# Cross attention written out over its 32 units, with the weighted sums, the norm and the query split done per batch inside it, and queries and keys read in place

## The chip, the cores and the metric

The kernel runs on one NeuronCore of one Trainium2 chip. The metric is the device time of one execution in microseconds (us), as the median of several runs. A profiled execution gives the trace that is read below; TensorE is called PE there, VectorE DVE, ScalarE ACT, GpSimd POOL and SyncE SP.

## What is computed

Two layers run over x of shape 4 x 256 x 256 (four batches, 256 rows of 256 features), stored as 8 tiles of 128 rows, two per batch. Each layer has an attention part and a mixture of experts. Between the two layers stands a cross attention, which is the place of this change. It takes the normalised x as queries (32 heads of 8 features) and a context of 256 rows as keys and values (8 heads of 8 features, each shared by four query heads), and its result is added to x:

```
qh = q.reshape(B, S, KV, G, D).transpose(0, 2, 3, 1, 4)      # KV = 8, G = 4, D = 8
kh = k.reshape(B, S, KV, D).transpose(0, 2, 1, 3)
scores = jnp.einsum('bkgsd,bktd->bkgst', qh, kh) / scale
weights = jax.nn.softmax(scores, axis=-1)
out = jnp.einsum('bkgst,bktd->bkgsd', weights, vh)
```

What stands before it is the end of layer 0's experts, x = x + w0 * y0 + w1 * y1, where y0 and y1 are the outputs of the two experts that each row was sent to.

## The kernel before

The kernel is a row of phases, each a block in which every engine has its own stream, with a barrier of all engines between blocks: attention and experts of layer 0 (`front_phase`, `expert_phase`), the cross attention (`cross_phase`), then attention and experts of layer 1.

**End of the experts.** POOL writes each finished tile of 128 expert rows to DRAM by an indirect DMA (L1327). When the last has landed (semaphore `back`), SP loads the two planes y0 and y1 back in eight DMAs of two tiles each (L1310), DVE adds them to x with their weights (L1461, 32 instructions in the whole kernel, 16 here) and takes each tile's statistics (`tile_stats`, L124). Then comes the barrier.

**Start of the cross attention.** DVE makes mean and variance of the 8 tiles (L166), POOL the reciprocal root (`pow`, L157), DVE the normalised rows `xn` (L204, 8 tiles), in the class `Norm`. POOL then blanks columns of `xq` and `vals` (L1571 to L1574). `xq` is the query operand in bf16: each head has 64 columns, of which 48 hold its 8 features six times over, as high part three times, middle part twice and low part once, and three more hold the negated row maximum in three parts. `split_queries(b)` on DVE makes the parts of batch b: `high` (L1605), the remainder (L1607), `mid` (L1609) and the low part (L1611). ACT's `spread_queries(b)` copies `high` three times and `mid` twice into `xq` (L1673). SP's `fill` then copies the queries of two heads to `xslot` (L1549) and their keys from DRAM to `kslot` (L1551); PE reads these slots and not `xq`. After the first batch's slots SP issues `load_pieces`, five DMAs of 1 MB with layer 1's attention weights (L118).

**The units.** There are 32 units, one per batch and key head, and one step k per unit, in which each engine works at a fixed lag from the unit it names: PE transposes the queries of unit k+1 (plain) and of unit k-2 (shifted, with the maxima in it, L1726), ACT copies both from PSUM (`qt`, L1688), PE makes four raw scores of unit k (L1741), DVE takes their maxima (L1629, four instructions a unit), POOL splits these into three parts (L1585 to L1593), PE makes unit k-3's scores less the maximum (L1751), ACT their exponents (L1696), PE the output of a pair of units (L1779), ACT copies it (L1703), PE turns it back (L1763), and DVE divides and adds it to x (L1649 to L1657). Every second step DVE also copies values (L1639), and at a batch's last pair it takes the statistics of two tiles again. PSUM has two banks for raw scores, so PE makes a new one when DVE has finished the last but one.

`sweep` runs the steps: eight written out (`step(0, j)`), then a hardware loop over batches 1 to 3 with eight steps in its body, whose wait values and addresses come from registers, then eight written out. The splits of batches 1 to 3 all stand in the first eight steps, after the maxima of units 1, 2 and 3.

## Time and profile before

| | us |
|---|---|
| median of 3 runs (1280.28 to 1284.96) | 1280.38 |
| profiled execution | 1280.61 |
| its span, first to last instruction | 1278.8 |
| last expert DMA issued by POOL, to the first cross matmul on PE | 480.04 to 510.97 |
| 32 units and their ends | 510.97 to 652 |

All starts are in us from the span's start. A timeline row gives the start, the length, the engine, the line in the kernel, the operation, what is written and read, how many instructions are merged, and in brackets how long the engine was idle before it and what ended that. The page cuts the span into 40 slices of 32 us.

### The profile page before, as it was taken

How to read it: one execution, taken by the hardware profiler on the slowest of the kernel's cores; microseconds unless marked ns; L12 is line 12 of the kernel's file. 1: busy time of each engine (PE TensorE's matmuls, PEld its weight loads, DVE VectorE, ACT ScalarE, POOL GpSimd, SP SyncE). 2: the span in 40 equal slices, each digit the busy share in tenths (PEclk: the TensorE clock that was granted, in tenths of full speed). 3: DMA queues.
4: the chain of work that ended last, by engine and by line, in shares of the span. 5: the costliest groups of instructions: out<-in, count | busy, mean ns of one | idle time of the engine just before them, and what ended most of it. 6: DMA issues, size and time to landing. Idle time of an engine off the chain costs nothing. (4 is left out here: it accounts for less than half of the span.)

```text
span 1278.8 us, 22416 instructions
## 1 busy us (share of the span) xinstructions
PE 1091.6 (85%) x6440; PEld 757.4 (59%) x6440; DVE 702.9 (55%) x2492; ACT 630.4 (49%) x1801; POOL 399.5 (31%) x590
## 2 busy tenths in 40 slices
PE   3569999898399990699958999999995899999994
PEld 1558778797266550244436777777774566666652
DVE  5899988673224445788755647455553123332323
ACT  6235545454244330788866677676774342222221
POOL 4274555543200332332206344344353100000132
PEclk9989999999699995599979999999998899999997
DMA  9970000004271213511000000000014434040013
GB/s 326 296 198 2 1 18 1 18 25 191 63 310 52 104 66 106 203 63 49 25 0 2 1 2 19 2 2 18 2 36 196 145 149 198 1 193 5 17 46 131
DMA packets 44714, 104.89 MB, mean 82 GB/s; under 512 B 3456, under 2 KB 38080, under 8 KB 41920
## 3 DMA queue, kind: packets, MB, share of 16 engines
q1 hardware_dynamic: 40864, 93.33, 20.8%
q0 software_dynamic: 3744, 10.24, 2.3%
q8 instruction: 54, 0.88, 0.3%
q14 instruction: 52, 0.43, 0.1%
HBM read 67.03 MB, written 32.33 MB: 78 GB/s over the span
## 5 line engine op out<-in xcount | busy, mean ns | idle before, releaser
L1353 PE MATMUL bank<-ring,e_xsT 128*128 x552 | 263.4, 600 | 0.7 <-ACT e_xsT L1394 0.7
L696 ACT ACTIVATE a_p<-a_p,a_nmax 128x128 f32<-128x128 f32 (+1 forms) x384 | 170.1, 444 | 168.5 <-DVE a_nmax L1064 168.2
L845 POOL TENSOR_TENSOR a_p<-a_p,a_rinv 128x256 f32<-128x256 f32 x192 | 154.7, 826 | 242.7 <-DVE a_rinv L1072 242.5
L1427 DVE TENSOR_TENSOR e_hid<-e_up,bank 128x256 f32<-128x256 f32 x138 | 58.1, 421 | 238.1 <-ACT e_up L1401 179.9
L1401 ACT ACTIVATE e_up<-bank 128x256 f32<-128x256 f32 x138 | 52.9, 383 | 267.6 <-PE bank L1353 267.5
L1327 POOL DMA_INDIRECT ys<-rows,e_home x46 | 44.2, 960 | 361.5 <-DVE rows L1436 360.6
L1353 PEld LDWEIGHTS bank<-ring,e_xsT 128*128 128x128 f32 x552 | 105.1, 192 | 76.8 <-issue 70.1
L1064 DVE CUSTOM_DVE_ANT_0 a_p<-bank,con 128x128 f32<-128x128 f32 (+1 forms) x384 | 115.8, 353 | 47.9 <-issue 47.6
L1372 PE MATMUL bank<-ring,e_hidT 128*128 x552 | 141.8, 380 | 0.0
L535 PE MATMUL bank<-a_yb,whi_qkv 128*128 128x256 f32 x640 | 135.6, 308 | 7.1 <-DVE a_yb L1024 4.5
L535 PEld LDWEIGHTS bank<-a_yb,whi_qkv 128*128 128x128 f32 x640 | 103.8, 196 | 31.4 <-issue 23.3
L1076 DVE TENSOR_TENSOR a_oT<-bank,a_oT 128x256 fp32r<-128x256 f32 (+1 forms) x96 | 49.1, 512 | 120.9 <-ACT a_oT L736 120.6
L569 PE MATMUL bank<-a_kT,a_qT 64*128 64x256 f32 (+3 forms) x768 | 109.8, 348 | 3.0 <-POOL a_qT L852 2.0
L616 PE MATMUL bank<-whi_o,a_oT 128*128 128x256 f32 x512 | 109.6, 309 | 0.0
L1372 PEld LDWEIGHTS bank<-ring,e_hidT 128*128 128x128 f32 x552 | 94.3, 191 | 7.2
L704 ACT ACTIVATE a_pT<-bank 128x384 f32<-128x384 f32 x192 | 82.0, 476 | 29.1 <-PE bank L578 28.6
L1629 DVE TENSOR_REDUCE x_nmax<-bank 128x2 f32<-128x512 f32 x128 | 81.5, 685 | 24.9 <-PE bank L1741 24.1
L535 PE MATMUL bank<-a_yb,wlo 128*128 128x256 f32 x320 | 92.1, 288 | 0.0
L616 PEld LDWEIGHTS bank<-whi_o,a_oT 128*128 128x128 f32 x512 | 81.9, 192 | 13.3 <-issue 11.0
L578 PE MATMUL bank<-con,a_p 128*128 128x128 f32 x576 | 81.7, 279 | 8.3 <-POOL a_p L845 7.6
L569 PEld LDWEIGHTS bank<-a_kT,a_qT 64*128 64x128 f32 (+1 forms) x768 | 72.3, 191 | 15.1 <-issue 2.9
L578 PEld LDWEIGHTS bank<-con,a_p 128*128 128x128 f32 x576 | 67.7, 145 | 11.7 <-POOL a_p L845 8.9
(205 smaller groups left out, 1928.4 us busy)
## 6 DMA issues: line engine op xcount, KB each, us to landing
ring<-wm SPq DMA_DIRECT2D x6, 6144.0 KB, 18.2
xs<-g_zero SPq DMA_DIRECT2D x2, 9252.0 KB, 60.5
wraw<-wa SPq DMA_DIRECT2D x10, 1024.0 KB, 11.8
rows<-xs SPq DMA_DIRECT2D x46, 128.5 KB, 2.0
k_rep<-ctx_rep SPq DMA_DIRECT2D x4, 1024.0 KB, 5.3
ring<-ys SPq DMA_DIRECT2D x16, 256.0 KB, 5.4
x_xslot<-x_xq SPq DMA_DIRECT2D x16, 256.0 KB, 2.6
keys<-k_part SPq DMA_DIRECT2D x4, 512.0 KB, 2.6
```

Source lines behind the costliest of these rows:

```text
L535: mm = nc.tensor.matmul(ps[:, i * S:(i + 1) * S], weights(wp, at, P), yb[b % 2][xp][:, k, :], start=(k == 0 and wp + xp == 0), stop=(k == ...
L569: mm = nc.tensor.matmul(psS[i][:, c0:c0 + n], lhs, rhs, start=True, stop=True)
L578: mm = nc.tensor.transpose(psT[i][:, j * P:(j + 1) * P], pr[u % 3][:, i, j * P:(j + 1) * P], ident)
L616: mm = nc.tensor.matmul(psW[:, t * D:(t + 1) * D], oT[u % 3][xp][:, i * S + t * P:i * S + (t + 1) * P], weights(wp, WO0 + c * D, D), start ...
L696: nc.scalar.activation(p, p, ACT.Exp, scale=-1.0, bias=nmax[u % 3][:, k:k + 1], accum_out=total[u % 3][:, k:k + 1]).then_inc(expd, 1)
L704: nc.scalar.activation(prT[u % 2][:, i, :], psT[i][:, 0:W], ACT.Copy).then_inc(t_sb, 1)
L845: nc.gpsimd.tensor_tensor(p, p, r[:, :, k:k + 1].to_broadcast([P, 2, n]), ALU.mult).then_inc(p_ok, 1)
L1064: nc.vector.tensor_tensor_reduce(pr[u % 3][:, i, c0:c0 + n], psS[i][:, c0:c0 + n], con[:, m:m + n], -lay.scale, 3.0e38, ALU.add, ALU.min, ...
L1353: mm = nc.tensor.matmul(psH[s % 2][:], xsT[:, t, k, :], ring[:, bass.ds(w, 2 * CF)], start=(k == 0), stop=(k == KB - 1))
L1372: mm = nc.tensor.matmul(psD[s % 2][:, 0:D], hidT[s % 2][:, k, :], ring[:, bass.ds(w, D)], start=(k == 0), stop=(k == FB - 1))
L1427: nc.vector.tensor_tensor(hid[s % 2], up[s % 2], psH[s % 2][:, CF:2 * CF], ALU.mult).then_inc(hid_ok, 1)
L1629: nc.vector.tensor_reduce(nmax[u % 2][:, t].rearrange("p (h e) -> p h e", e=2)[:, :, e], psS[e][:].rearrange("p (h s) -> p h s", h=2), AX_ ...
```

## The change

The end of layer 0's experts loses its loads and weighted sums, and the block ends after POOL's last DMA. In the cross attention SP issues the values, the keys of all batches (four DMAs of 512 KB to a tile `keys`), the eight loads of planes, and the five weight DMAs, in this order. DVE works on batch 0 alone ahead of the units: `combine` (the weighted sums), `row_moments`, `row_scales`, `normalize`, `split_queries`. ACT makes the first batch's `high` from x itself and spreads it. The same work of batch b is placed behind the maxima of units 8(b-1) to 8(b-1)+3, one piece each, and the two spreading copies of these batches are now POOL's. PE transposes straight from `xq` and multiplies with `keys`; the slots and their DMAs are gone, and POOL writes the maxima's parts into `xq`. There is no hardware loop: all steps are written out. `Norm` is deleted.

```diff
+            if lay.n == 0:
+                return
...
-                if lay.n == 0:
-                    for t in (2 * q, 2 * q + 1):
-                        dve.wait_ge(mixed, 4 * q + 3 + t % 2)
-                        tile_stats(nc, g, "x", t)
...
-    def sweep(engine, step):
-        for j in range(XKV):
-            step(0, j)
-        with engine.Fori(1, NB) as b:
-            for j in range(XKV):
-                step(b, j)
-        for j in range(XKV):
-            step(NB, j)
...
+    STEPS = range(-1, UNITS + 9)
+    MOM = 2 * TS + 1
...
+    def unit(k, lag):
+        n = k - lag
+        return (n, n % XKV, n // XKV) if 0 <= n < UNITS else None
+    def opening(k, at):
+        b, r = divmod(k - at, XKV)
+        return b + 1 if r == 0 and 0 <= b < NB - 1 else None
...
-            def fill(w, tiles, keys):
-                sp.dma_start(xslot[:, w], xq[:, tiles, 2 * XG * w:2 * XG * (w + 1), :].rearrange("p t h c -> p t (h c)")
-                             ).then_inc(slot_in[w], 16)
-                sp.dma_start(kslot[:, 2 * w:2 * w + 2, :], keys).then_inc(slot_in[w], 16)
-            sp.wait_ge(blank, 1)
-            for b in range(2):
-                sp.wait_ge(split, 4 if b == 0 else 4 * NB)
-                sp.wait_ge(spread, 2 if b == 0 else 2 * NB)
-                if b == 0:
-                    for w in range(PAIRS):
-                        fill(w, slice(0, TS), keys[0, :, 2 * w:2 * w + 2, :])
-                    load_pieces(sp, g, 1)
-            with sp.Fori(1, NB) as b:
-                for w in range(PAIRS):
-                    sp.wait_ge(p_mm, b * (4 * XKV) + 4 * (2 * w + 2 - XKV))
-                    fill(w, bass.ds(b * TS, TS), keys[bass.ds(b, 1), :, 2 * w:2 * w + 2, :].rearrange("o p h t -> (o p) h t"))
+            for b in range(NB):
+                sp.dma_start(keys[:, b], g["keys_dram"][b]).then_inc(keys_in[b], 16)
+            sp.wait_ge(g["back"][0], 16 * NSLOT)
+            for b in range(NB):
+                for k in range(2):
+                    row = k * NB * S + b * S
+                    sp.dma_start(planes[k][:, tiles_of(b), :],
+                                 g["ys_dram"][0][row:row + S, :].rearrange("(t p) d -> p t d", p=P)).then_inc(got[k][b], 16)
+            load_pieces(sp, g, 1)
...
+            def power(b):
+                pool.wait_ge(moment, MOM * (b + 1))
+                nc.gpsimd.tensor_tensor(scale[:, 1, tiles_of(b)], scale[:, 0, tiles_of(b)], con[:, C_HALF:C_HALF + TS], ALU.pow).then_inc(powed, 1)
...
+            def spread_queries(b, i):
+                part, lo, hi = [(high, 0, 3), (mid, 3, 5)][i]
+                pool.wait_ge(split, 4 * b + 1 + 2 * i)
+                src = part[:, tiles_of(b)].rearrange("p t (h o c) -> p (t h) o c", o=1, c=XD)
+                nc.gpsimd.tensor_copy(xq[:, tiles_of(b), :, lo * XD:hi * XD].rearrange("p t h (r c) -> p (t h) r c", c=XD),
+                                      src.to_broadcast([P, TS * XKV * XG, hi - lo, XD])).then_inc(spread, 1)
...
+            def combine(b):
+                for k in range(2):
+                    dve.wait_ge(got[k][b], 16)
+                    for t in range(b * TS, (b + 1) * TS):
+                        if k:
+                            dve.wait_ge(mixed, 4 * b + 1 + t % TS)
+                        nc.vector.scalar_tensor_tensor(out=x[:, t, :], in0=planes[k][:, t, :], scalar=wgt[:, k, t:t + 1],
+                                                       in1=x[:, t, :], op0=ALU.mult, op1=ALU.add).then_inc(mixed, 1)
+            def row_moments(b):
+                for t in range(TS):
+                    dve.wait_ge(mixed, 4 * b + 3 + t)
+                    tile_stats(nc, g, "x", b * TS + t).then_inc(moment, 1)
+                for t in range(TS):
+                    dve.wait_ge(moment, MOM * b + t + 1)
+                    nc.vector.bn_aggr(mv[:, b * TS + t, :], g["stat"][:, b * TS + t, :]).then_inc(moment, 1)
+                dve.wait_ge(moment, MOM * b + 2 * TS)
+                nc.vector.tensor_scalar(scale[:, 0, tiles_of(b)], mv[:, tiles_of(b), 1], EPS, None, ALU.add).then_inc(moment, 1)
+            def row_scales(b):
+                dve.wait_ge(powed, b + 1)
+                nc.vector.scalar_tensor_tensor(out=scale[:, 2, tiles_of(b)], in0=mv[:, tiles_of(b), 0], scalar=-1.0,
+                                               in1=scale[:, 1, tiles_of(b)], op0=ALU.mult, op1=ALU.mult).then_inc(shifted_ok, 1)
+            def normalize(b):
+                dve.wait_ge(shifted_ok, b + 1)
+                for t in range(b * TS, (b + 1) * TS):
+                    nc.vector.tensor_scalar(xn[:, t, :], x[:, t, :], scale[:, 1, t:t + 1], scale[:, 2, t:t + 1],
+                                            ALU.mult, ALU.add).then_inc(normed, 1)
+            def split_high(b):
+                dve.wait_ge(normed, TS * (b + 1))
+                nc.vector.tensor_copy(high[:, tiles_of(b)], xn[:, tiles_of(b), :]).then_inc(split, 1)
...
+            combine(0)
+            row_moments(0)
+            row_scales(0)
+            normalize(0)
...
+                if opening(k, 0):
+                    combine(opening(k, 0))
+                if opening(k, 1):
+                    row_moments(opening(k, 1))
+                if opening(k, 2):
+                    row_scales(opening(k, 2))
+                    normalize(opening(k, 2))
+                    split_high(opening(k, 2))
+                if opening(k, 3):
+                    split_queries(opening(k, 3))
...
+            def first_high():
+                act.wait_ge(shifted_ok, 1)
+                for t in range(TS):
+                    ins = nc.scalar.activation(high[:, t, :], x[:, t, :], ACT.Identity, scale=scale[:, 1, t:t + 1], bias=scale[:, 2, t:t + 1])
+                    ins.then_inc(split if t == TS - 1 else high_ok, 1)
+                act.wait_ge(high_ok, 1)
```

SP's queue at the start of the cross attention, where `x_` marks the tiles of this phase. Before:

```order
L1546 DMA x_tok<-ctx_tok 128x512
L1549 DMA x_xslot<-x_xq 128x2x512
L1551 DMA x_kslot<-keys 128x512
...
L118 DMA wraw_7732<-wa 128x2048 x5
```

and now:

```order
L1427 DMA x_tok<-ctx_tok 128x512
L1429 DMA x_keys<-keys 128x2048 x4
L1434 DMA x_planes<-ys 128x2x256 x8
L118 DMA wraw_7674<-wa 128x2048 x5
```

The keys now stand ahead of the planes on the queue, the planes have come over from the block before, and the slots' pairs are gone.

DVE from the last weighted sums to the first maxima. Before:

```order
L1461 SCALAR_TENSOR_TENSOR x<-ring_53,wgt,x 128x256 x4
L124 BN_STATS stat<-x 128x6 x2
L1287 UNCONDITIONAL_BRANCH
L1597 UNCONDITIONAL_BRANCH
L1599 CAST x_ident<-con 128x128
L166 BN_AGGR mv<-stat 128x2 x8
L175 TENSOR_SCALAR qd<-mv 128x8
L186 SCALAR_TENSOR_TENSOR qd<-mv,qd 128x8
L204 TENSOR_SCALAR x_xn<-x,qd 128x256 x8
L1605 CAST x_high<-x_xn 128x512
```

and now:

```order
L1567 CAST x_ident<-con 128x128
L1491 SCALAR_TENSOR_TENSOR x<-x_planes,wgt,x 128x256 x4
L124 BN_STATS stat<-x 128x6 x2
L1500 BN_AGGR mv<-stat 128x2 x2
L1502 TENSOR_SCALAR x_scale<-mv 128x2
L1506 SCALAR_TENSOR_TENSOR x_scale<-mv,x_scale 128x2
L1512 TENSOR_SCALAR x_xn<-x,x_scale 128x256 x2
L1524 TENSOR_TENSOR x_xn<-x_xn,x_high 128x512
```

The barrier now stands ahead of the sums, and two tiles instead of eight are summed and normalised there.

DVE in units 8 to 10, the first of batch 1 (they prepare batch 2). Before, in the loop's body (register operations and waits are left out), one value copy and one output stood behind the maxima of every second unit:

```order
L1639 COPY x_vals<-x_tok 128x4x8
...
L1649 RECIPROCAL x_rinv<-bank 128x16
...
L1651 TENSOR_TENSOR x_add<-bank,x_rinv 128x128
...
L1657 TENSOR_TENSOR x<-x,x_add 128x2x2x16
```

and now, from behind the maxima of unit 8:

```order
L1491 SCALAR_TENSOR_TENSOR x<-x_planes,wgt,x 128x256 x4
L1546 COPY x_vals<-x_tok 128x4x8
L1554 RECIPROCAL x_rinv<-bank 128x16
L1556 TENSOR_TENSOR x_add<-bank,x_rinv 128x128
L1560 TENSOR_TENSOR x<-x,x_add 128x2x2x16 x2
L1539 TENSOR_REDUCE x_nmax<-bank 128x2 x4
L124 BN_STATS stat<-x 128x6 x2
L1500 BN_AGGR mv<-stat 128x2 x2
L1502 TENSOR_SCALAR x_scale<-mv 128x2
L1539 TENSOR_REDUCE x_nmax<-bank 128x2 x4
L1506 SCALAR_TENSOR_TENSOR x_scale<-mv,x_scale 128x2
L1512 TENSOR_SCALAR x_xn<-x,x_scale 128x256 x2
```

The sums, moments, scales and rows of the next batch now stand between the maxima, and they come again eight units later for the last one.

## Rows read from the trace of the kernel before

**Rows 1.** The page, the granted TensorE clock in 40 slices of 32 us

```profile
PEclk9989999999699995599979999999998899999997
```

**Rows 2.** Windows; columns: stretch, busy per engine (count), granted clock, DMA share, GB/s

```profile
484.00:485.00 1.00, 0.00 (x0) 0.00 (x0) 0.00 (x0) 0.00 (x0) 0.00 (x0) 0.50 1.00 335
...
518.00:522.00 4.00, 2.06 (x14) 0.97 (x14) 3.90 (x7) 2.35 (x3) 2.23 (x5) 0.50 1.00 424
...
572.00:600.00 28.00, 27.02 (x233) 11.75 (x235) 24.09 (x54) 25.08 (x44) 8.58 (x39) 1.00 0.18 56
```

**Rows 3.** Timeline from the last expert DMA to the planes' first sums

```profile
480.04 0.96 POOL L1327 DMA_INDIRECT ys<-rows,e_home  x1 [0.30 <-issue]
482.50 3.96 SPq L1310 DMA_DIRECT2D ring<-ys  x8
485.26 1.67 DVE L1461 SCALAR_TENSOR_TENSOR x<-ring,wgt,x 128x256 f32<-128x256 f32 x4 [5.99 <-DMA ring<-ys]
486.86 0.74 DVE L124 BATCH_NORM_STATS2 stat<-x 128x6 f32<-128x256 f32 x2
```

**Rows 4.** Timeline from the barrier to the first cross matmul

```profile
495.75 0.63 DVE L166 BATCH_NORM_AGGREGATE mv<-stat 128x2 f32<-128x6 f32 x8
496.42 0.17 DVE L175 TENSOR_SCALAR qd<-mv 128x8 f32<-128x8 f32 x1
496.67 1.67 POOL L157 TENSOR_TENSOR qd<-qd,con 128x8 f32<-128x8 f32 x1 [15.68 <-DVE qd L175]
498.31 3.50 POOL L1571 MEMSET x_xq<- 128x4096 bf16 x1
...
498.58 6.10 DVE L204 TENSOR_SCALAR x_xn<-x,qd 128x256 f32<-128x256 f32 x8
...
504.61 0.41 DVE L1605 CAST x_high<-x_xn 128x512 bf16<-128x512 f32 x1
505.05 1.48 ACT L1673 ACTIVATE x_xq<-x_high 128x1536 bf16<-128x1536 bf16 x1 [27.58 <-DVE x_high L1605]
505.05 0.69 DVE L1607 TENSOR_TENSOR x_xn<-x_xn,x_high 128x512 f32<-128x512 f32 x1
...
506.44 1.04 ACT L1673 ACTIVATE x_xq<-x_mid 128x1024 bf16<-128x1024 bf16 x1
507.56 0.75 SPq L1549 DMA_DIRECT2D x_xslot<-x_xq  x1
...
510.97 0.59 PE L1726 MATMUL bank<-x_ident,x_xslot 128*128 128x128 bf16 x4 [32.16 <-DMA x_kslot<-keys]
```

**Rows 5.** Line L204, the eight normalising instructions: ns min, median, max

```profile
L204 DVE TENSOR_SCALAR x_xn<-x,qd x8: 394/400/3844, 498.6 to 504.3; 128x256 f32<-128x256 f32 x8
```

**Rows 6.** Timeline around the last maxima of unit 3, in the written-out steps

```profile
527.84 1.28 ACT L1696 ACT_TABLE_LOAD   x1
...
530.47 0.69 DVE L1629 TENSOR_REDUCE x_nmax<-bank 128x2 f32<-128x512 f32 x1 [2.02 <-PE bank L1741]
```

**Rows 7.** Timeline of ACT's query copies, one a step, at the low clock

```profile
537.51 1.02 ACT L1688 ACTIVATE x_qt<-bank 128x1024 bf16<-128x1024 bf16 x1 [0.37 <-PE bank L1726]
...
541.50 1.02 ACT L1688 ACTIVATE x_qt<-bank 128x1024 bf16<-128x1024 bf16 x1 [0.37 <-PE bank L1726]
```

**Rows 8.** Timeline of DVE in the loop, units 14, 15 and 16

```profile
570.15 1.29 DVE L1629 TENSOR_REDUCE x_nmax<-bank 128x2 f32<-128x512 f32 x2 [0.38 <-PE bank L1741]
571.97 1.29 DVE L1629 TENSOR_REDUCE x_nmax<-bank 128x2 f32<-128x512 f32 x2 [0.53 <-PE bank L1741]
...
574.48 0.75 DVE L124 BATCH_NORM_STATS2 stat<-x  x2
575.30 2.48 DVE L1629 TENSOR_REDUCE x_nmax<-bank 128x2 f32<-128x512 f32 x4
578.16 1.29 DVE L1629 TENSOR_REDUCE x_nmax<-bank 128x2 f32<-128x512 f32 x2 [0.38 <-PE bank L1741]
```

**Rows 9.** Timeline of layer 1's start, two tiles scaled by ACT

```profile
657.50 1.08 ACT L668 ACTIVATE a_xr<-x,a_coef 128x256 f32<-128x256 f32 x2
```

**Rows 10.** POOL's groups by shape; columns: busy us, mean ns of one

```profile
L299 POOL TENSOR_TENSOR wlo<-wraw,whi_o 128x2048 fp32r<-128x2048 f32 x4 | 18.2, 4551 | 0.0
```

More of the change, by code:

```diff
@@ L1501, in cross_phase @@
     blank = sem("x_blank")
+    ident_ok = sem("x_ident_ok")
     vals_ok = sem("x_vals")
-    slot_in = [sem(f"x_slot_in{w}") for w in range(PAIRS)]
     t_mm = sem("x_t_mm")
@@ L1666, in _ @@
+                back = unit(k, 8)
+                if back and back[1] % 2 == 0:
+                    add_output(back[1] // 2, back[2])
         @block.scalar
         def _(act):
-            def spread_queries(b):
-                tiles = slice(b * TS, (b + 1) * TS)
-                for i, (part, lo, hi) in enumerate([(high, 0, 3), (mid, 3, 5)]):
-                    act.wait_ge(split, 4 * b + 1 + 2 * i)
-                    src = part[:, tiles].rearrange("p t (h o c) -> p (t h) o c", o=1, c=XD)
-                    nc.scalar.activation(xq[:, tiles, :, lo * XD:hi * XD].rearrange("p t h (r c) -> p (t h) r c", c=XD),
-                                         src.to_broadcast([P, TS * XKV * XG, hi - lo, XD]), ACT.Copy).then_inc(spread, 1)
@@ L1690, in step @@
+            first_high()
+            spread_queries(0)
+            spread_queries(1)
+            for k in STEPS:
+                if unit(k, -1) or unit(k, 2):
+                    take_turned(k)
+                at, out = unit(k, 3), unit(k, 7)
                 for q in range(4):
                     if at:
-                        n, u, c = at
-                        if since(n, 4) and q % 2 == 0:
-                            act.wait_ge(o_mm, (c * PAIRS + u // 2) * 2 - 3 + q // 2)
-                        act.wait_ge(p_mm, n * 4 + q + 1)
@@ new lines, in raw_scores @@
+            def raw_scores(k, q):
+                n, u, c = unit(k, 0)
+                t, e = divmod(q, 2)
+                half = slice(64 * e, 64 * e + 64)
+                if q == 0:
+                    pe.wait_ge(t_sb, k + 1)
+                    if u == 0:
+                        pe.wait_ge(keys_in[c], 16)
+                if q >= 2 or n >= 1:
+                    pe.wait_ge(m_ok, n * 4 + q - 1)
+                for h in range(2):
+                    mm = nc.tensor.matmul(psS[e][:, h * S:(h + 1) * S], qt[(k - 1) % 2][half, h * S + t * P:h * S + (t + 1) * P],
+                                          keys[half, c, u, :], start=True, stop=True)
+                mm.then_inc(s_mm, 1)
@@ new lines, in less_max @@
+            def less_max(k, q):
+                n, u, c = unit(k, 3)
+                t, e = divmod(q, 2)
+                half = slice(64 * e, 64 * e + 64)
+                if q == 0:
+                    pe.wait_ge(t_sb, k + 1)
+                if q >= 2 or n >= 1:
+                    pe.wait_ge(expd, n * 4 + q - 1)
+                nc.tensor.matmul(psP[e][:], keys[half, c, u, t * P:(t + 1) * P], qt[(k - 1) % 2][half, 2 * S:4 * S],
+                                 start=True, stop=True).then_inc(p_mm, 1)
@@ L1768, in output @@
+            def output(k):
                 for m, lag in ((0, 6), (1, 7)):
-                    at = unit(b, j, lag)
+                    at = unit(k, lag)
                     if at and at[1] % 2 == 0:
@@ L1813, in program @@
             "sent": [sem(f"sent{n}") for n in range(2)],
+            "back": [sem(f"back{n}") for n in range(2)],
             "row_in": [sem(f"row_in{t}") for t in range(NSLOT)],
```

430 lines of the change are left out of this document (166 added, 264 removed).

## The prediction

> **What bounds the kernel now.** The change touches 480 to 652 us only, so I read that stretch in order. First the page's clock row [rows 1]: slices 15 and 16 (480 to 544 us) are at half speed, the 1.2 GHz level, and the slices behind them near 2.4 GHz. Then the timeline, which splits the stretch into two parts with different limits.
>
> The head is a serial chain. POOL issues the last expert DMA at 480.04 for 0.96 us. SP loads the planes from 482.50 and the first sums start at 485.26 [rows 3]. All eight tiles are summed before the barrier, all eight are normalised behind it, then batch 0's queries are split, spread, sent through a slot DMA (507.56), and PE starts at 510.97 [rows 4]. One thing inside is no arithmetic: of the eight normalising instructions the median is 0.40 us, but one took 3.84 [rows 5], the first one, which starts 0.27 us behind POOL's 3.50 us memset and ends 0.6 behind its end [rows 4].
>
> The units are an overlap of four engines. In the window 572 to 600, eight steps of 3.5 us, DVE is busy for 24.1 and ACT for 25.1 of 28 us, PE for 27.0 as modelled [rows 2]. What decides here is whose added work lengthens a step. DVE answers it: unit 14's maxima have waits of 0.38 and 0.53 us on PE, unit 15's four follow one another without any, and ahead of these stand two extra statistics instructions of 0.75 us together [rows 8]. Unit 16's maxima have their usual 0.38 wait again, so nothing of the 0.75 was won back. DVE work put ahead of an odd unit is paid in full. Put ahead of an even unit, it should fill the 0.38 and 0.53, as PE goes on with its transposes and the output meanwhile.
>
> **The head, after.** The barrier now follows POOL's last DMA: 481.0, and 0.3 for the barrier, an estimate. SP's queue holds values and keys (0.26 and 4 x 0.52 MB) ahead of batch 0's planes (2 x 0.26 MB). Large rows moved at 424 GB/s and planes at 335 [rows 2]. The fixed part of a load is 2.0 us: 2.76 from issue to first use [rows 3] less 0.26 MB at 335. So the planes are in at 481.3 + 2.0 + 2.36 MB/424 (5.6) + 0.52 MB/335 (1.6) = 490.5. If the keys did not stand in the way, five issues of 0.5 us (eight took 3.96 [rows 3]) would give about 487.3; if everything moved at 250 GB/s, 494.8.
>
> From there: two of four sums, 0.8 (half of 1.67 [rows 3]); two statistics 0.74, two aggregates and one scalar operation with their waits, 1.3 in all [rows 3, 4]; POOL's power, at most 1.67, which is for 8 columns and here is for 2: I take 1.2 with its waits; one DVE operation 0.2 [rows 4]; ACT's two Identity tiles 1.1 [rows 9]; ACT's spreads 1.48 and 1.04 [rows 4], while DVE makes the parts beside them. Sum 7.1, so PE starts at 497.7 (no slot DMA, which cost 510.97 - 507.56 = 3.4). POOL's memsets run from 481 to 486, while DVE waits for the planes, so the 3.4 us stall goes too, and nothing takes its place. Gain 510.97 - 497.7 = **13.3 us**, bounds 9 (slow keys) and 16.5 (keys not in the way).
>
> The five weight DMAs move from behind the first slots to about 488; they are used at 652, so their time costs nothing. The slot DMAs of batches 1 to 3 were issued three units early and hid; their removal gains nothing.
>
> **The first eight units.** Before, three splits of 2.2 us (0.41 + 0.69 + 0.41 + 0.69 [rows 4]) stood there, 6.6 us of DVE, and ACT had spreads of 2.5 us for each. Now one batch's whole preparation stands there: sums 1.67 [rows 3], moments 1.3, scales and rows 0.2 + 2 x 0.40 [rows 5] + cast 0.41 with waits 1.6, remainder, mid and low 1.8: 6.4 us. DVE is even. ACT loses 7.5 us of spreads, which matters in one place: unit 3's last maximum waited 2.02 us on PE, held by exponents, behind ACT's spreads and its table load of 1.28 [rows 6]. The table load stays. I take **1.5 us** of gain, between 0 and 2.
>
> **Batches 2 and 3 (units 8 to 11 and 16 to 19).** Here DVE had nothing to prepare before. Each opening adds 6.4 us. Sums stand behind unit 8 and scales behind unit 10, both ahead of an odd unit: paid in full. Moments and remainder stand ahead of an even unit and fill 0.38 + 0.53 each: 6.4 - 1.8 = 4.6. The engines behind these steps wait with DVE: PE for the maxima, ACT for PE.
>
> POOL's two spreading copies are new, and no row shows one. A copy of 1536 elements costs 1.3 us at the memset's rate (3.50 us for 4096 [rows 4]) and 3.4 at a two-input operation's (4.55 us for 2048 [rows 10]). It reads one input, so I take 2. Behind it on POOL stands the next unit's maxima split, needed two steps later: covered. But it can hold up DVE's next operations, values and output (rows 5 show what a POOL operation does to a DVE one). The maxima read PSUM; I assume they run on. With some of the copy behind the values and output, I take 1.2 us an opening, between 0 and 3.4. Together 5.8 twice: **11.6 us** of loss; bounds 7 (twice 3.5, if DVE's added work fills more waits) and 19 (twice 6.4 + 3.1).
>
> The Trainium skill, "GPSIMD Engine Reference", section Key points, says that POOL shares its SBUF interfaces with DVE, in contention with DVE operations in a two-port mode or with two SBUF inputs. By it the reading of rows 5 holds, and with both copies in the way of such operations the sum would be that of the second rival.
>
> **The loop.** Its wait values came from registers, now from constants. The step with the statistics shows no delay beyond them [rows 8], and I take 0; at most 2 us of gain. A loss would need instruction loading to stall, which the written-out first steps don't show while weights move at 424 GB/s [rows 2].
>
> **Sum.** 1280.6 (profiled execution) - 13.3 - 1.5 + 11.6 = **1277.4 us**. The median of the runs is 0.2 lower than that execution, inside the rounding of all this. About 0.5%, 6.4 us, is what a measurement of this kernel can tell from no change.
>
> **Rivals.**
> 1. *The head gains more, or the openings cost less.* The planes' packets pass the keys' (16.5 instead of 13.3), and the openings cost twice 4.4 instead of 5.8 since the waits on PE vanish in more steps: 1277.4 - 3.2 - 2.8 = 1271.4. For it: DVE was idle for 3.9 of 28 us [rows 2]. Against it: one queue carries both, and the 0.75 in rows 8 was paid whole. "DMA: Bandwidth & Descriptors" of the Trainium skill, section Queues, rings and completion order, says that one engine's descriptors are taken in ring order; by it the planes would wait, as I have it. Chance 0.24.
> 2. *POOL's copies hold DVE.* At 2.2 ns an element the two copies last 3.4 and 2.3 us; if DVE waits for both in full, each of the two openings costs 4.6 + 5.7 instead of 5.8, and the first eight units 4 more: 1277.4 + 9 + 4 = 1290; with the first copy alone, 1282. For it: the 3.84 us in rows 5. Against it: the maxima, most of DVE's work there, read PSUM. It decides above 3 us of held time per opening, from where the kernel is slower than before. Chance 0.12.
> 3. *The clock stays low.* Before, a step at the low level took 541.50 - 537.51 = 3.99 us [rows 7], against 3.5. Should PE stay at 1.2 GHz through units 8 to 23, 16 x 0.49 = 7.8 us come on top: 1285.2, slower than before. For it: PE idles in the openings as it did in the first units, all at the low level. Against it: DVE sets those steps, and units 12 to 15 and 20 to 23 are as dense as before. It decides from 7 low steps. Chance 0.14.
> 4. The change doesn't shorten the head since something unseen stands in it: within rivals 2 and 3.
>
> **How the numbers follow.** My forecast has 0.50, its own range 1273 to 1282. The range over the cases is 1270 to 1287: it leaves out the far end of rivals 2 and 1. Faster by over 0.5% (below 1274): rival 1 nearly whole and a little of the forecast, 0.27. Slower by over 0.5% (above 1286.8): the far ends of rivals 2 and 3, 0.09. The rest, 0.64, is within it.
>
> **What would show it.** PE's first cross matmul at 497.7 (494 by rival 1, if the planes pass). The first sums at about 490. Eight normalising tiles of 0.40 us, none of 3.8. Steps of 3.5 us away from the openings; the four steps from unit 8 on longer by 5.8 us in all, with DVE busy nearly throughout. POOL's copies at 2 and 1.3 us, and any DVE operation of 2 us or more beside one is rival 2. A clock row with more than two low slices is rival 3. The forecast is wrong if the openings cost less than 4 or more than 8 us each, or if the head shortens by less than 10.

## The result, and the profile after

| | before | after |
|---|---|---|
| median of 20 runs each, us | 1280.82 | 1277.57 |
| ratio, 95% interval | | 0.9971 [0.9962, 0.998] |
| profiled execution / its span | 1280.61 / 1278.8 | 1275.28 / 1273.5 |

The change makes the kernel 0.29% faster (0.2 to 0.38), inside the band that the prediction called the same, and the median of the runs is 0.2 us from its 1277.4. The sum came out so closely because several of its terms missed and their errors cancelled. The stages show which. For all kernels here they are cut in the same way: "head" runs from POOL's last expert DMA to PE's first cross matmul, the units from ACT's first query copy on. These are after's rows of ACT's query copies in step -1 (which prepares unit 0), in steps 8, 16 and 24, and of the last one (timeline of ACT; columns as in [rows 3]):

```profile
501.39 0.60 ACT L1619 ACTIVATE x_qt<-bank 128x512 bf16<-128x512 bf16 x1 [0.87 <-PE bank L1653]
...
535.74 1.10 ACT L1619 ACTIVATE x_qt<-bank 128x1024 bf16<-128x1024 bf16 x1
...
568.74 1.02 ACT L1619 ACTIVATE x_qt<-bank 128x1024 bf16<-128x1024 bf16 x1
...
602.97 1.02 ACT L1619 ACTIVATE x_qt<-bank 128x1024 bf16<-128x1024 bf16 x1
...
633.87 0.60 ACT L1619 ACTIVATE x_qt<-bank 128x512 bf16<-128x512 bf16 x1
```

| stage, us | before | after | difference | predicted |
|---|---|---|---|---|
| head | 30.93 | 21.41 | -9.5 | -13.3 |
| first eight units | 37.17 | 34.35 | -2.8 | -1.5 |
| units 8 to 15 | 29.23 | 33.00 | +3.8 | +5.8 |
| units 16 to 23 | 29.03 | 34.23 | +5.2 | +5.8 |
| unit 24 to the end | 31.61 | 30.90 | -0.7 | 0 |

They add up to -4.1 us, where the prediction's terms make -3.2. The rest of the profiled executions' 5.3 lies outside these stages: 0.7 of it stands ahead of the change already (POOL's last issue is at 479.36 instead of 480.04 [rows 3]), as executions differ by a few us.

**The head.** After's timeline from the last expert DMA to the first cross matmul, the rows that answer to [rows 3, 4]:

```profile
479.36 0.96 POOL L1219 DMA_INDIRECT ys<-rows,e_home  x1 [0.30 <-issue]
...
482.99 0.34 SPq L1427 DMA_DIRECT2D x_tok<-ctx_tok  x1
482.99 3.51 POOL L1468 MEMSET x_xq<- 128x4096 bf16 x1 [2.67 <-POOLq L1178]
483.03 3.55 DVE L1567 CAST x_ident<-con 128x128 bf16<-128x128 f32 x1 [4.44 <-PEq L1178]
483.38 1.85 SPq L1429 DMA_DIRECT2D x_keys<-keys  x4
485.27 6.79 SPq L1434 DMA_DIRECT2D x_planes<-ys  x8
...
493.11 1.67 DVE L1491 SCALAR_TENSOR_TENSOR x<-x_planes,wgt,x 128x256 f32<-128x256 f32 x4 [6.53 <-DMA x_planes<-ys]
...
500.77 0.59 PE L1653 MATMUL bank<-x_ident,x_xq 128*128 128x128 bf16 x4 [22.64 <-ACT x_xq L1608]
```

The prediction's path was 1.26 us from POOL's issue to the open barrier, 9.2 to the planes, 7.2 to PE. The trace has 3.63 (482.99 - 479.36), 10.12 and 7.66. The 2.37 us at the barrier are the largest miss. What holds it is a row that the timeline leaves out, the drain of POOL's queue at the block's end (instructions of the block's line: ns min, median, max, first and last start in us), after and before:

```profile
L1178 POOLq DRAIN  x2: 4112/4124/4135, 478.6 to 1257.2; - x2
```

```profile
L1287 POOLq DRAIN  x2: 4104/4108/4112, 479.3 to 1261.8; - x2
```

POOL's drain takes 4.1 us in both. From 478.6 it lasts until about 482.7, and the cross attention's first work stands at 482.99. It overlaps POOL's last DMA and ends 3.4 us behind the issue of that DMA. Before, it lay from 479.3 to 483.4, beside the planes' loads and sums, while the barrier opened only at 495.5: it was free. The change took away the loads and sums that the barrier had waited for, so that the drain's end now opens it.

The normalising stall of [rows 5] is gone:

```profile
L1512 DVE TENSOR_SCALAR x_xn<-x,x_scale x8: 405/408/412, 496.9 to 582.1; 128x256 f32<-128x256 f32 x8
```

It reappears on another instruction. The memset of POOL now meets DVE's cast of the identity, which takes 3.55 us beside POOL's 3.51. Here DVE has nothing else to do until the planes are in at 493.11, so it is covered.

**The openings.** Timeline of POOL and DVE in the openings of batches 2 and 3, the third step, as far as the two engines meet:

```profile
549.07 1.46 POOL L1450 COPY x_xq<-x_high 128x1536 bf16<-128x1536 bf16 x1
549.40 1.34 DVE L1560 TENSOR_TENSOR x<-x,x_add 128x64 f32<-128x64 f32 x2
...
583.30 1.46 POOL L1450 COPY x_xq<-x_high 128x1536 bf16<-128x1536 bf16 x1
...
583.63 1.34 DVE L1560 TENSOR_TENSOR x<-x,x_add 128x64 f32<-128x64 f32 x2
```

Two additions that take 0.36 us in other steps take 1.34: DVE is held until POOL's copy ends. The maxima behind them take their usual 2.47. The Trainium skill says in "GPSIMD Engine Reference", Key points, that POOL's SBUF interfaces are shared with DVE, with contention for two-port modes and for two SBUF inputs. The additions read two SBUF inputs, so the trace agrees.

The clock row of the page reads 5, 6 in slices 15 and 16 where [rows 1] has 5, 5, and 8 instead of 9 in slice 18:

```profile
PEclk9989999999699995698979999999998899999997
```

Windows in the second and third openings show what this dip is (columns as in [rows 2]):

```profile
550.00:552.00 2.00, 0.60 (x4) 0.21 (x4) 2.00 (x5) 0.51 (x2) 0.53 (x1) 1.00 0.00 0
...
553.00:554.00 1.00, 1.00 (x11) 0.70 (x10) 0.97 (x3) 0.63 (x2) 0.70 (x2) 0.50 0.00 0
...
577.00:579.00 2.00, 2.00 (x15) 0.70 (x16) 1.92 (x7) 1.63 (x3) 1.62 (x6) 0.50 0.00 0
...
588.00:590.00 2.00, 2.00 (x15) 0.42 (x14) 1.97 (x4) 1.96 (x3) 1.69 (x6) 0.52 0.00 0
```

PE falls to the 1.2 GHz level three times, for 3.4 us each (552.4 to 555.8, 576.3 to 579.7, 586.5 to 589.9), once in units 8 to 15 and twice in 16 to 23. Ahead of the first, PE was busy for 0.60 of 2 us. Before, the clock rose at 543.4 and stayed up to the end of the units.

### The profile page after: what moved, and what is told of

Its sections match the earlier page's. It is cut to its first block and busy times, and to the rows that moved or that the text cites. A ratio compares the mean times of both kernels' runs of the same rounds, so it can differ in the third digit from the quotient of the medians.

```text
span 1273.5 us, 21717 instructions
## 1 busy us (share of the span) xinstructions
PE 1090.3 (86%) x6440; PEld 755.2 (59%) x6440; DVE 704.4 (55%) x2497; ACT 626.2 (49%) x1797; POOL 409.8 (32%) x599
## 5 line engine op out<-in xcount | busy, mean ns | idle before, releaser
L1625 ACT ACTIVATE x_pT<-bank 128x512 f32<-128x512 f32 x128 | 70.8, 605 | 17.1 <-PE bank L1696 16.8
```

The costliest lines, as they stand in the source:

```text
L1625: nc.scalar.activation(pT[u % 4][:, q // 2, q % 2], psP[q % 2][:], ACT.Exp, scale=float(1.0 / np.sqrt(np.float32(XD)))).then_inc(expd, 1)
```

## The experiments

The stages of every kernel, cut as above, with the number of low stretches of the clock in units 8 to 15 and 16 to 23:

| kernel | head | to unit 8 | 8 to 15 | 16 to 23 | 24 to end | low |
|---|---|---|---|---|---|---|
| before | 30.93 | 37.17 | 29.23 | 29.03 | 31.61 | 0, 0 |
| after | 21.41 | 34.35 | 33.00 | 34.23 | 30.90 | 1, 2 |
| planes_first | 14.61 | 33.14 | 34.31 | 34.24 | 30.90 | 2, 2 |
| unroll_only | 31.31 | 37.55 | 28.04 | 28.04 | 30.90 | 0, 0 |
| out_first | 22.11 | 34.32 | 32.00 | 33.09 | 30.90 | 0, 1 |
| all_ahead | 30.58 | 33.01 | 29.33 | 29.25 | 30.91 | 0, 0 |
| all_ahead_pf | 25.19 | 32.40 | 29.26 | 29.26 | 32.22 | 0, 0 |
| odd_pieces | 14.27 | 32.43 | 30.75 | 30.66 | 30.90 | 0, 0 |
| early_writes | 21.24 | 33.72 | 34.42 | 34.26 | 32.22 | 2, 2 |
| together | 12.89 | 32.65 | 30.62 | 30.66 | 30.91 | 0, 0 |

planes_first, unroll_only, out_first and all_ahead ran on one chip (before: 1282.20), the other four on another (before: 1279.79). Each ratio is against before on the same chip.

### planes_first: the keys out of the planes' way

Of the changed kernel, only the order on SP's queue:

```diff
-            sp.dma_start(tok, g["ctx_tok_in"]).then_inc(loaded, 16)
-            for b in range(NB):
-                sp.dma_start(keys[:, b], g["keys_dram"][b]).then_inc(keys_in[b], 16)
             for b in range(NB):
                 for k in range(2):
...
+                if b == 0:
+                    sp.dma_start(keys[:, 0], g["keys_dram"][0]).then_inc(keys_in[0], 16)
+                    sp.dma_start(tok, g["ctx_tok_in"]).then_inc(loaded, 16)
+            for b in range(1, NB):
+                sp.dma_start(keys[:, b], g["keys_dram"][b]).then_inc(keys_in[b], 16)
```

> The changed kernel with SP's queue in another order: batch 0's planes first, then batch 0's keys and the values, the other planes, the other keys, the weights. Theory Q (the planes queue behind the keys' 2 MB on one queue): the first weighted sums start at about 487.2 instead of 493.1, held then by POOL's memsets, which end at 487.1; PE's first cross matmul about 5.9 us earlier (494.9); the whole kernel 5.5 us faster than the changed one, about 1272. Rival P (the planes' packets pass the keys' and what delayed them is the read after the last expert DMA): first sums within 1 us of 493, no change of the time.

Measured: 1273.76 us, ratio 0.9938 [0.9924, 0.9951]. Timeline of its head:

```profile
481.36 0.96 POOL L1219 DMA_INDIRECT ys<-rows,e_home  x1 [0.30 <-issue]
...
485.00 0.89 SPq L1431 DMA_DIRECT2D x_planes<-ys  x2
485.00 3.51 POOL L1470 MEMSET x_xq<- 128x4096 bf16 x1 [2.67 <-POOLq L1178]
485.04 3.55 DVE L1569 CAST x_ident<-con 128x128 bf16<-128x128 f32 x1 [4.44 <-PEq L1178]
...
488.31 1.67 DVE L1493 SCALAR_TENSOR_TENSOR x<-x_planes,wgt,x 128x256 f32<-128x256 f32 x4
...
495.97 0.58 PE L1655 MATMUL bank<-x_ident,x_xq 128*128 128x128 bf16 x4 [15.83 <-ACT x_xq L1610]
```

The sums start 3.31 us behind the planes' issue instead of 7.84, and 6.95 behind POOL's last issue instead of 13.75. They still start when their planes are in, and not when the cast that the memset holds is done: the shortest way from the issue of a plane's DMA to its landing is the same 3.3 us, and the sums' row starts 0.28 us before the cast's row ends. That landing is the last line of this kernel's view of `x_planes`:

```profile
DMA to landing us min/median/max: 3.3/5.9/6.2
```

So the head is 6.8 us shorter: 2.3 because SP no longer issues five other DMAs ahead of the planes (485.27 - 482.99 in after), 4.5 between the planes' issue and the sums. The barrier's 3.64 is still there. "DMA: Bandwidth & Descriptors" of the Trainium skill, section Queues, rings and completion order, has each DMA engine take its descriptors in ring order, and here the trace agrees: planes behind 2.4 MB of values and keys came late, ahead of them they did not. The openings were dearer than after's (34.31 instead of 33.00), with one low stretch more.

### early_writes: is it the drain that holds the barrier?

```diff
-                pool.wait_ge(added, (C - 1) * NSLOT + t + 1)
+                from_t = t if lay.n else min(t, NSLOT - 5)
+                pool.wait_ge(added, (C - 1) * NSLOT + from_t + 1)
...
-                                             acc[:, t, 0:D], None).then_inc(back, 16)
+                                             acc[:, from_t, 0:D], None).then_inc(back, 16)
```

> The changed kernel with layer 0's last four expert DMAs taken from the fifth last tile's rows, so that they are issued some 10 us earlier; the four tiles' rows are therefore not the right ones. Theory D (the barrier waits for POOL's drain of 4.1 us, which ends 2.4 us behind POOL's last indirect DMA): from DVE's last tile of layer 0 (start) to SP's first DMA of the cross attention 1.1 to 1.5 us instead of 4.8. Rival (entering the new block costs this time itself, whatever POOL did before): 4.8 again.

Measured: a single run, 1276.71 us; this kernel writes the fifth last tile's rows in place of the last four's, so only its trace is of use. The edit moved the last DMA by less than expected: it is issued 1.88 us ahead of DVE's last tile (480.00 and 481.88) where after issues it 1.19 behind. Timeline from the last expert DMA:

```profile
480.00 0.96 POOL L1220 DMA_INDIRECT ys<-rows,e_home  x1 [0.30 <-issue]
...
481.88 0.42 DVE L1329 TENSOR_TENSOR rows<-rows,bank 128x256 f32<-128x256 f32 x1 [0.44 <-PE bank L1265]
483.62 0.34 SPq L1428 DMA_DIRECT2D x_tok<-ctx_tok  x1
```

From DVE's last tile to SP's first DMA it is 1.74 us (483.62 - 481.88), a little over the 1.1 to 1.5 expected and far from the rival's 4.8. The barrier opened 3.62 us behind POOL's last issue, as in after (3.63). DVE's last instruction ended at 482.30, only 1.3 us ahead of SP's first issue; in planes_first it ended at 480.60, 4.4 ahead. The barrier keeps its distance from POOL's last indirect DMA and not from the compute engines. The drain's row in this run (the same view as above) shows more:

```profile
L1178 POOLq DRAIN  x2: 4144/6407/8670, 474.7 to 1259.3; - x2
```

Here the drain lasts 8.67 us, from 474.7 to 483.4, beside the last five DMAs. So 4.1 us is no fixed price. What stays fixed is its end, 3.4 us behind the issue of POOL's last indirect DMA in all ten kernels, and in after the drain at the end of the cross attention's block, with no indirect DMA in that block, takes 0.33 us (at 632.2). What POOL finishes in those 3.4 us, and whether another kind of DMA would shorten them, wasn't tried.

### unroll_only: the kernel before, without its hardware loop

```diff
-        for j in range(XKV):
-            step(0, j)
-        with engine.Fori(1, NB) as b:
-            for j in range(XKV):
-                step(b, j)
-        for j in range(XKV):
-            step(NB, j)
+        for b in range(NB + 1):
+            for j in range(XKV):
+                step(b, j)
...
-            with sp.Fori(1, NB) as b:
+            for b in range(1, NB):
```

> The kernel before with its hardware loop over batches written out, nothing else. Theory U (the wait values from registers cost DVE some time between its instructions, 0.7 us per eight steps): eight steps of 28.3 instead of 29.0 us in batches 1 to 3, the kernel about 2 us faster than before, 1278.8. Rival (the 0.7 us came from reading queries and keys in place, without slots): steps as before, 29.0 us, and no change of the time.

Measured: 1278.81 us, ratio 0.9975 [0.9962, 0.9989]. The whole change has 0.9971 [0.9962, 0.998]: the intervals show no difference between the two. Units 8 to 15 and 16 to 23 last 28.04 instead of 29.23 and 29.03. The loop's cost shows on DVE. In the loop the addition of every second unit waits 0.16 us on the instruction ahead of it on its own engine; written out, it doesn't. DVE's timeline of before, and then of unroll_only:

```profile
581.37 0.29 DVE L1651 TENSOR_TENSOR x_add<-bank,x_rinv 128x128 f32<-128x128 f32 x1
581.82 0.37 DVE L1657 TENSOR_TENSOR x<-x,x_add 128x64 f32 x2 [0.16 <-DVE x_add L1651]
```

```profile
569.47 0.29 DVE L1647 TENSOR_TENSOR x_add<-bank,x_rinv 128x128 f32<-128x128 f32 x1
569.80 0.37 DVE L1653 TENSOR_TENSOR x<-x,x_add 128x64 f32<-128x64 f32 x2
```

From one start to the next it is 0.45 us in the loop and 0.33 written out. The rows of that line in before name something that stands between, register operations of DVE's queue, 24 of them at 57 ns, and the line has none in unroll_only; that they make up the whole 0.16 is not shown:

```profile
L1657 DVEq FUSED_REGOPS  x24: 57/57/75, 552.8 to 632.1; - x24
```

By ACT's query copies the steps with an output last 3.74 us in the loop and 3.58 written out, and the step in which the loop turns 4.25 and 4.23 against 3.88 in these two batches. Four times 0.16 and once 0.35 make the 1.0 us of the second batch; the first has 0.2 more, in its second step. The prediction had looked for a delay beyond the statistics in [rows 8], where there is none; it stood in rows that it had not compared with a written-out step.

### out_first: the output ahead of the opening's work

DVE does the value copy and the output ahead of the opening's piece instead of behind it, so that POOL's copy meets other work:

```diff
+                if at and at[1] % 2 == 0:
+                    value_rows(at[0], at[1] // 2, at[2])
+                back = unit(k, 8)
+                if back and back[1] % 2 == 0:
+                    add_output(back[1] // 2, back[2])
                 if opening(k, 0):
                     combine(opening(k, 0))
...
-                if at and at[1] % 2 == 0:
-                    value_rows(at[0], at[1] // 2, at[2])
-                back = unit(k, 8)
-                if back and back[1] % 2 == 0:
-                    add_output(back[1] // 2, back[2])
```

> The changed kernel with DVE's value copy and output placed ahead of the opening work of a step, not behind it, so that maxima follow the high parts directly. Theory C (POOL's spreading copy of 1.46 us holds DVE's last additions to x, 1.34 us instead of 0.36, once in each of the openings of batches 2 and 3, and does not hold maxima): no addition over 0.4 us, about 1.0 us less in each of the two openings, the kernel 2 us faster than the changed one. Rival (the pair of additions is slow for another reason, or the copy holds whatever DVE does next): the maxima behind the high parts become longer by the same 1 us and the time stays.

Measured: 1276.86 us, ratio 0.9962 [0.9947, 0.9976]. DVE and POOL in the third step of the opening:

```profile
551.17 0.38 DVE L1560 TENSOR_TENSOR x<-x,x_add 128x64 f32<-128x64 f32 x2
...
552.81 2.47 DVE L1539 TENSOR_REDUCE x_nmax<-bank 128x2 f32<-128x512 f32 x4
```

```profile
552.96 1.46 POOL L1450 COPY x_xq<-x_high 128x1536 bf16<-128x1536 bf16 x1 [1.00 <-DVE x_high L1517]
```

The additions are back at 0.38, and four maxima right beside the copy take 2.47, as elsewhere: reading PSUM, they are not held. That settles what is held and what isn't. The gain does not follow as cleanly: the ratio's interval overlaps that of after, 0.9971 [0.9962, 0.998]. The two batches became 1.0 and 1.1 us shorter, but each also lost one low stretch of the clock. Batches with openings last 32.0 us with no such stretch (one batch), 33.0 and 33.1 with one, and 34.2 to 34.4 with two, over after, planes_first, out_first and early_writes alike: about 1.15 us for each. The last stage agrees, in which all kernels but before do the same work: 30.90 us without a low stretch, and 32.22 with one, in early_writes and all_ahead_pf. So the held second may be worth nothing by itself, or only through the clock. That stays open.

### all_ahead: the sums and the norm of all batches ahead of the units

```diff
...
-            combine(0)
-            row_moments(0)
-            row_scales(0)
-            normalize(0)
+            for b in range(NB):
+                combine(b)
+                row_moments(b)
+            for b in range(NB):
+                row_scales(b)
+                normalize(b)
...
-                if opening(k, 0):
-                    combine(opening(k, 0))
-                if opening(k, 1):
-                    row_moments(opening(k, 1))
                 if opening(k, 2):
-                    row_scales(opening(k, 2))
-                    normalize(opening(k, 2))
                     split_high(opening(k, 2))
```

> The changed kernel with sums, moments, scales and rows of all four batches ahead of the units as before the change, the splits staying in their steps. Theory H (the per batch split shortens the head by the work of three batches, and DVE pays it back in the units): the head longer by 3 x (1.6 + 1.2 + 1.0) = 11 to 12 us, less where planes arrive meanwhile, the openings of batches 2 and 3 shorter by about 3.5 us each and the first eight units by 2 to 3, so the kernel 1 to 3 us slower than the changed one, near 1279.5. Rival (the split per batch gains nothing, the openings pay back all): the same time or faster, 1277.5 or below.

Measured: 1276.41 us, ratio 0.9961 [0.995, 0.9973]; after's is 0.9971 [0.9962, 0.998]. The intervals show no difference, so the expected loss of 1 to 3 us did not come and the rival held. Against after the head is 9.2 us longer and the units are 10.0 shorter. As the change places them, the pieces cost in the units what their absence gains in the head: the split per batch moves time and saves none. Units 8 to 15 still last 29.33 instead of unroll_only's 28.04; the 1.3 us between them stand beside the query split and POOL's copies, the main work that all_ahead has there and unroll_only has not.

### all_ahead_pf: the same with planes_first's order

The two diffs together.

> All batches' sums, moments, scales and rows ahead of the units, together with the queue order of planes_first. It tells whether the per batch split is worth something once the planes come early. Theory W (it is a wash: DVE is the engine that both the head and the units wait for, so its work costs about the same in either place): from POOL's last expert DMA to the first cross matmul 23.8 us (planes_first 14.6, plus the 9.2 by which all_ahead's head was longer than the changed kernel's), the units as in all_ahead (33.0, 29.3, 29.3 us per batch), in all within 1.5 us of planes_first. Rival (with the planes early, the split per batch pays): 4 us or more slower than planes_first.

Measured: 1270.47 us, ratio 0.9929 [0.9916, 0.9942], against planes_first's 0.9938 [0.9924, 0.9951]: no difference that the intervals allow. The head is 10.6 us longer than planes_first's (25.19, where 23.8 was expected), and the units 9.5 shorter, though the last stage is 1.3 longer at a low clock. With all_ahead this gives the same answer twice: from where the change puts them, the sums and the scales ahead of odd units, moving the pieces to the head or back is worth nothing that can be measured.

### odd_pieces: the pieces ahead of even units

planes_first, with the pieces one or two units elsewhere, so that each stands ahead of an even unit, whose maxima wait on PE anyway:

```diff
-                if opening(k, 0):
-                    combine(opening(k, 0))
+                if opening(k, -1):
+                    combine(opening(k, -1))
...
-                if opening(k, 2):
-                    row_scales(opening(k, 2))
+                if opening(k, 3):
+                    row_scales(opening(k, 3))
...
-                if opening(k, 3):
-                    split_queries(opening(k, 3))
+                if opening(k, 5):
+                    split_queries(opening(k, 5))
...
-                    if opening(k, 2 + i):
-                        spread_queries(opening(k, 2 + i), i)
+                    if opening(k, 3 + 2 * i):
+                        spread_queries(opening(k, 3 + 2 * i), i)
```

> planes_first with the pieces of a batch's preparation moved: sums behind step -1 (7, 15 for the later batches), moments behind 1, scales and high parts behind 3, the split behind 5, so that each piece stands ahead of the maxima of an even unit. Theory A (the waits of 0.45 and 0.28 us in an even unit's maxima are filled by work put ahead of them, and no output stands behind the high parts, so POOL's copy holds nothing): the eight steps of batches 1 and 2 take 31.5 us each instead of 34.3, the first eight 1 us less than 33.1; 6 us faster than planes_first. Rival (the openings cost what DVE's work is, wherever it stands): 34.3 as before and the same time as planes_first.

Measured: 1263.73 us, ratio 0.9876 [0.9861, 0.989]. That is 0.6% below planes_first by their ratios, 7.9 us where 6 were expected. The batches with openings take 30.75 and 30.66 us instead of planes_first's 34.31 and 34.24. DVE's timeline from the sums of the first opening on, and below it two windows of the units:

```profile
525.74 1.67 DVE L1493 SCALAR_TENSOR_TENSOR x<-x_planes,wgt,x 128x256 f32<-128x256 f32 x4
527.32 2.48 DVE L1541 TENSOR_REDUCE x_nmax<-bank 128x2 f32<-128x512 f32 x4
...
530.81 2.68 DVE L1541 TENSOR_REDUCE x_nmax<-bank 128x2 f32<-128x512 f32 x4
533.41 0.74 DVE L124 BATCH_NORM_STATS2 stat<-x 128x6 f32<-128x256 f32 x2
```

```profile
545.00:565.00 20.00, 18.25 (x158) 7.75 (x157) 19.50 (x46) 17.12 (x29) 8.08 (x27) 1.00 0.01 2
565.00:590.00 25.00, 23.62 (x198) 10.13 (x191) 23.62 (x54) 21.66 (x38) 11.18 (x36) 1.00 0.01 2
```

The four maxima behind the sums merge into one row without an idle time: the waits on PE of [rows 8] are filled. DVE is busy for 19.5 of 20 us and the clock is whole throughout. An opening costs 2.7 us here over unroll_only's 28.04, for the same instructions that cost 6.2 in planes_first. At 1.15 us each, some 2.3 of these 3.5 us go with the two low stretches. The rest is left for the filled waits and for POOL's copy, which no output of DVE meets here; no run parts the two. Why the clock stays up here is not shown by a run of its own either; it goes with the new placing.

### together: all that was found

odd_pieces, with three more edits: batch 0's planes are loaded by SP at the end of the experts, ahead of the barrier, into the old ring; the memset is cut per batch, the first at the head, the others in the openings; and the rest waits accordingly.

```diff
+            sp.wait_ge(back, 16 * NSLOT)
             if lay.n == 0:
+                for k in range(2):
+                    sp.dma_start(planes[k][:, 0:TS, :], g["ys_dram"][0][k * NB * S:k * NB * S + S, :].rearrange("(t p) d -> p t d", p=P)
+                                 ).then_inc(got[k][0], 16)
                 return
...
-            nc.gpsimd.memset(xq[:, :, :, 6 * XD:XR].rearrange("p t h c -> p (t h) c"), 0.0).then_inc(blank, 1)
+            def blank_queries(b):
+                nc.gpsimd.memset(xq[:, tiles_of(b), :, 6 * XD:XR].rearrange("p t h c -> p (t h) c"), 0.0).then_inc(blank, 1)
...
+            blank_queries(0)
...
                 if opening(k, 1):
                     power(opening(k, 1))
+                    blank_queries(opening(k, 1))
```

> odd_pieces with two things more: batch 0's two planes are issued by SP ahead of the barrier (behind its wait for the expert DMAs), and POOL blanks the query columns of one batch at a time (0.9 us instead of 3.5 ahead of the first sums). Theory: the first sums start 2 us earlier against POOL's last expert DMA than in odd_pieces, since neither the barrier nor the blanking stands ahead of them; the kernel 2 us faster than odd_pieces. Rival (barrier and blanking are hidden behind the planes' landing): the same time as odd_pieces.

Measured: 1260.95 us, ratio 0.9851 [0.9837, 0.9865]. Timeline of its head:

```profile
481.98 0.96 POOL L1222 DMA_INDIRECT ys<-rows,e_home  x1 [0.30 <-issue]
...
484.44 0.88 SPq L1201 DMA_DIRECT2D ring<-ys  x2
...
485.77 0.99 DVE L1575 CAST x_ident<-con 128x128 bf16<-128x128 f32 x1 [4.55 <-PEq L1178]
487.21 1.68 DVE L1499 SCALAR_TENSOR_TENSOR x<-ring,wgt,x 128x256 f32<-128x256 f32 x4 [0.45 <-DMA ring<-ys]
...
494.87 0.58 PE L1661 MATMUL bank<-x_ident,x_xq 128*128 128x128 bf16 x4 [14.11 <-ACT x_xq L1616]
```

SP issues the planes 2.46 us behind POOL's last DMA, as before the change [rows 3], so the drain lies beside their flight. The sums start 5.23 us behind that DMA against odd_pieces' 6.61, 1.4 us earlier where 2 were expected. Of this 1.17 is the earlier issue (2.46 instead of 3.63) and 0.2 a shorter flight (2.77 instead of 2.98). The smaller memset gains nothing here: the identity's cast takes 0.99 us beside it (3.55 beside the whole), but the sums wait for their planes in both kernels. The head is 12.89 us against odd_pieces' 14.27, the same 1.4. The intervals of the two ratios overlap, so the ratio alone doesn't show it, and the stages do. This version is 1.5% faster than before and 1.2% than after, by their ratios.

## Why the prediction was right in its total and where its steps failed

The total and the direction held. One of the prediction's own signs did not: it called itself wrong "if the head shortens by less than 10", and the head shortened by 9.5. Step by step:

- **"0.3 for the barrier, an estimate": failed.** It was the one term of the head that no row carried, and with POOL's 0.96 ahead of it, it was 2.4 us short (3.63 from POOL's last issue instead of 1.26). The prediction asked what the moved loads wait for and didn't ask what the block's end waits for. The drain was in the trace of before, hidden by the work beside it; early_writes ties the barrier to POOL's last indirect DMA, 3.4 us ahead of the drain's end. Had the term been taken from the drain's end, 479.3 + 4.1, the barrier would have stood at 483.4 instead of 481.3 and the head come out at about -11.
- **"The planes are in at 490.5": 9.2 us behind the barrier, measured 10.1.** Keys and planes share one queue in order, as said, and planes_first gives the price of that: 6.8 us. Rival 1's half on passing packets fell: the planes came behind the keys. Its other half had the openings at 4.4 each, 8.8 in all, and against before they cost 9.0; but that is 11.2 less the loop's 2.2, and not waits that vanish. The prediction saw the other order of issue ("if the keys did not stand in the way") and priced it at 3.2, about half of what it is worth.
- **The chain from the sums to PE: 7.2 us predicted, 7.66 measured.** Right. The normalising tiles are 0.41 us each, and the stall went, though to an instruction with cover and not away altogether ("nothing takes its place" was wrong in words, not in time).
- **First eight units: -1.5 predicted, -2.8 measured.** The term was mis-sized, outside its bounds of 0 to 2. The last maximum of unit 3 waits 0.56 us instead of 2.02 [rows 6], which is 1.46 of it. The clock rose 30.5 us behind the first query copy (at 531.9) instead of 31.8 (at 543.4), so little of it comes from there; how the rest divides wasn't tried. Timeline of after's DVE:

```profile
517.92 0.69 DVE L1539 TENSOR_REDUCE x_nmax<-bank 128x2 f32<-128x512 f32 x1 [0.56 <-PE bank L1684]
```

- **Openings: 5.8 each predicted; against unroll_only's 28.04, 5.0 and 6.2 measured.** The size held, its make-up didn't. Without low stretches an opening costs 4.0 (out_first's 32.0 less 28.04), where 4.6 of DVE work net of filled waits was said, and the clock adds 1.15 for each of the three. POOL's copy takes 1.46 and 1.04 us, not 2 and 1.3, and holds the additions for 1.0, as the 1.2 had it; but no run shows that this second reaches the end time. Rival 2 (the copies hold DVE for 3 us and more) fell in its size; that a copy of POOL holds an operation of DVE, it had right.
- **"The loop: I take 0, at most 2": failed in the taking.** The loop costs 1.0 to 1.2 us per eight units in two batches and 0.7 in the last stage. unroll_only's ratio of 0.9975 [0.9962, 0.9989] is not told apart from after's 0.9971.
- **Rival 3, the clock:** not through sixteen steps, but in three stretches of 3.4 us. They go with about 3.4 us instead of 7.8.

So the head's -13.3 was 3.8 too much. Against it stand 1.3 more from the first units and 2.9 from the loop. In the openings DVE's smaller share (4.0 for 5.8) and the clock's unforeseen one (3.4 in all) nearly cancel. A total that agrees to 0.2 us proves none of its terms.

Of the 4.1 us of the stages, then, 2.9 are the loop written out. The main idea, starting PE after one batch instead of four, gains 9.5 us at the head and 2.8 in the first eight units and gives 11.2 back in two openings, counted against the written-out 28.04: about 1.1 are left, which the intervals don't tell from nothing. all_ahead shows that moving the pieces is a wash; odd_pieces shows that it need not be.

## What to carry to other kernels

A block ends when the last queue's drain ends, so look up where each drain ends before taking away work that hid it: on POOL 3.4 us behind the issue of the last indirect DMA. When work is moved from a serial head into overlapped steps, put each piece where the busiest engine waits anyway; the same instructions cost 6.2 us as the change places them, two low stretches of the clock included, and 2.7 ahead of even units. And on a queue that one engine fills, issue first what the next instruction needs.

## What the runs showed of the hardware that was not expected

- POOL's drain ends 3.4 us behind the issue of its last indirect DMA, whether it lasts 4.1 us or, in early_writes, 8.7. In the same view of after, the drains of ACT, DVE and PE take 0.4 to 1.1.
- A DVE instruction can be held until a POOL one ends: the identity's cast takes 3.55 us beside a memset of 3.51, and 0.99 beside one of 0.95. The maxima, read from PSUM, are not held (2.47 beside a copy, 2.48 alone).
- POOL's one-input copy in bf16 takes 0.95 ns an element (1464 ns for 1536) and 1.01 (1037 for 1024), little more than the memset's 0.86 (3512 for 4096).
- TensorE's clock can fall to 1.2 GHz for single stretches of 3.4 us within a busy phase, and each goes with 1.1 to 1.3 us more in its stage.
- This hardware loop, with waits and addresses from registers, cost 0.16 us in each step with an output and 0.35 at its turn.
